# A graph transformer layer on one core: first counting loop ahead of the statistics, context times output weights as one product, softmax scaling by ScalarE, outputs stored in 112 and 13 rows

**Profiler page.** How to read it: one execution, slowest core, us unless ns; L and a number is a source line. 1 busy time by engine, 2 the same in 40 slices (tenths; PEclk the granted TensorE clock), 3 DMA queues, 4 the chain that set the end, 5 groups by cost and what they waited for, 6 DMA issues and landing times.

```text
span 1951.9 us, 28998 instructions
## 1 busy us (share of the span) xinstructions
PE 1901.1 (97%) x8749; PEld 1532.1 (78%) x8749; DVE 1583.6 (81%) x2090; ACT 587.9 (30%) x670; POOL 727.2 (37%) x329
## 2 busy tenths in 40 slices
PE   5999988999999999999999999999999999999998
PEld 5988777777777777777777777777777777777777
DVE  6855777988888888888888888888888888888886
ACT  3242335223323232232332222332323223233221
POOL 1125545433333333333333333333333333333330
PEclk9989999999999999999999999999999999999999
DMA  4111211222222222222222222222222222222211
GB/s 148 44 30 62 81 44 43 86 85 77 86 86 84 78 85 86 86 86 86 86 78 84 80 81 85 77 86 86 85 77 85 86 86 86 86 86 78 83 58 44
DMA packets 46805, 153.46 MB, mean 79 GB/s; under 512 B 5384, under 2 KB 5509, under 8 KB 46396
## 3 DMA queue, kind: packets, MB, share of 16 engines
q1 hardware_dynamic: 46780, 153.13, 24.3%
HBM read 151.83 MB, written 1.28 MB: 78 GB/s over the span
## 4 chain that ended last, share of the span: by engine, by line
PE 93%; DVE 4%; DMA 1%; issue 1%; ACT 1%; POOL 0%; SPq 0%; DVEq 0%; ACTq 0%
PE psum L1406 29%; PE psum L1405 29%; PE psum L1407 29%; PE psum L1466 2%; PE psum L1615 2%; DMA xm<-x 1%; PE psum L1427 1%; DMA h<-x 0%; DVE bn L978 0%; DVE attn L1304 0%; DVE h L1250 0%; DVE h L1253 0%; DVE r_lo L953 0%; DVE h L988 0%; POOL w_lo L582 0%
## 5 line engine op out<-in xcount | busy, mean ns | idle before, releaser
L1355 DVE SCALAR_TENSOR_TENSOR h<-psum,attn,h 125x512 f32<-125x512 f32 x819 | 606.1, 747 | 230.6 <-PE psum L1407 227.8
L1405 PE MATMUL psum<-w_hi,r_hi 128*125 128x512 f32 x1626 | 644.2, 396 | 6.8 <-DVE h L1322 4.5
L1406 PE MATMUL psum<-w_hi,r_lo 128*125 128x512 f32 x1626 | 645.6, 397 | 0.0
L1407 PE MATMUL psum<-w_lo,r_hi 128*125 128x512 f32 x1626 | 644.0, 396 | 0.0
L661 POOL TENSOR_TENSOR t_all<-raw 128x1024 f32<-128x1024 f32 x126 | 306.2, 2430 | 798.6 <-DVE unit_lo L953 676.6
L1405 PEld LDWEIGHTS psum<-w_hi,r_hi 128*125 128x125 f32 x1626 | 303.8, 187 | 86.1 <-issue 4.9
L1406 PEld LDWEIGHTS psum<-w_hi,r_lo 128*125 128x125 f32 x1626 | 302.7, 186 | 76.0
L1407 PEld LDWEIGHTS psum<-w_lo,r_hi 128*125 128x125 f32 x1626 | 302.2, 186 | 76.3
L1406 PE MATMUL psum<-unit_hi,r_lo 128*125 128x512 f32 x882 | 350.5, 397 | 0.0
L1405 PE MATMUL psum<-unit_hi,r_hi 128*125 128x512 f32 x882 | 349.7, 396 | 0.0
L1407 PE MATMUL psum<-unit_lo,r_hi 128*125 128x512 f32 x882 | 348.6, 395 | 0.0
(11 more groups left out here) (197 smaller groups left out, 1230.0 us busy)
## 6 DMA issues: line engine op xcount, KB each, us to landing
raw<-L_ffn_value_weight SPq DMA_DIRECT2D x252, 512.0 KB, 3.7
raw<-L_mix_w_qkv SPq DMA_DIRECT2D x3, 1024.0 KB, 10.6
raw<-L_gnn_Wr_t SPq DMA_DIRECT2D x3, 1024.0 KB, 9.9
raw<-L_gnn_Wl_t SPq DMA_DIRECT2D x3, 1024.0 KB, 6.3
raw<-L_ffn_value_weight SPq DMA_DIRECT2D x2, 1024.0 KB, 4.8
xm<-x SPq DMA_DIRECT2D x1, 1250.0 KB
out<-xm SPq DMA_DIRECT2D x5, 250.0 KB
h<-x SPq DMA_DIRECT2D x1, 1120.0 KB
```

The source lines that it names most:

```text
L1355: dve.scalar_tensor_tensor(out=h[:, t, :], in0=bank_at(PAIR_BANK[name])[0:TP, :], scalar=weight(p, kind, t), in1=h[:, t, :], op0=ALU.mult, ...
L1405: pe.matmul(dest, lhs[0], rhs[0], start=start, stop=False, **more)
L1406: pe.matmul(dest, lhs[1], rhs[0], start=False, stop=False, **more)
L1407: return pe.matmul(dest, lhs[0], rhs[1], start=False, stop=stop, **more)
```

**Timings so far.**

| | us |
|---|---|
| median of 3 runs | 1953.78 |
| the profiled execution, its time | 1954.02 |
| the profiled execution, its span | 1951.9 |
| TensorE busy | 1901.1 (97%) |
| VectorE busy | 1583.6 (81%) |
| ScalarE busy | 587.9 (30%) |
| GpSimd busy | 727.2 (37%) |
| waits of TensorE from 0 to 460 us, the longest | 13.8, for ScalarE's normalized rows |

**Reference program.**

```python
xn = layernorm(x)                                   # x: 625 nodes x 512
# graph part, three times: mean over neighbours (10,625 edges), two 512x512 products, norm, PReLU
agg = segment_sum(h[src], dst, 625) / maximum(cnt, 1)
h = prelu(layernorm(residual + agg @ Wl.T + bl + h @ Wr.T) * g + b)
# linear attention: 8 heads of 64
q, k, v = split(rmsnorm(xn) * w @ w_qkv, 3)         # k, v with 8 memory slots appended
q = softmax(q, over the 64 channels) * 64 ** -0.5
k = softmax(k, over nodes)
context = einsum('bhdn,bhen->bhde', k, v)
mix = rmsnorm(einsum('bhde,bhdn->bhen', context, q) @ w_out + b_out)
x = x + h + mix
# 128 experts, all of them for every node
attn = softmax(scales / (distance(layernorm(x), positions) + 0.1))      # 625 x 128
x = x + einsum('btn,btd,nde->bte', attn, layernorm(x), value_w) @ out_W.T + out_b
```

**Modification.** Four things. VectorE's one-hot loop of block 0 and TensorE's count of block 0 come ahead of the statistics of x and of the first transposes, each later block one place earlier; ScalarE splits the k and v weights and loads the square root's table ahead of the standard deviations. The context of two heads is multiplied by its rows of the output weights (four products of 512 columns, "cw"), and q by the result; the context times q (eight products, "oTa" and "oTb") goes. The context is computed transposed and in four parts between the q projections, and its softmax factor is applied where cw is read. In the experts' softmax ScalarE, not VectorE, multiplies by the reciprocal sums and scales the first expert's result; GpSimd adds the two weights of a pair. Each of the five stores is two transfers, of 112 and of 13 rows.

```diff
 # jobs and their banks
-    mix += [("q", 0), ("q", 1), ("q", 2), ("q", 3), ("ctx", 0), ("hT", 0, 0), ("hT", 0, 1), ("qT", 0),
-            ("qT", 1), ("qT", 2), ("q", 4)]
-    mix += [("oTa", j) for j in range(J)] + [("hT", 0, 2), ("qT", 3), ("qT", 4), ("hT", 0, 3)]
-    mix += [("oTb", j) for j in range(J)] + [("hT", 0, 4)]
+    mix += [("q", i) for i in range(T)] + [("ctx", 0), ("qT", 0), ("qT", 1)]
+    mix += [("cw", j) for j in range(J)]
+    mix += [("qT", 2), ("qT", 3), ("hT", 0, 0), ("hT", 0, 1), ("qT", 4), ("hT", 0, 2), ("hT", 0, 3), ("hT", 0, 4)]
 ...
 # SyncE, the end
-                sp.dma_start(out[t * TP:(t + 1) * TP, :], xm[:, t, :]).then_inc(stored, 16)
+                for at in (slice(0, 112), slice(112, TP)):
+                    sp.dma_start(out[t * TP + at.start:t * TP + at.stop, :], xm[at, t, :]).then_inc(stored, 16)
 ...
 # GpSimd
+                if name == "T2":
+                    pool.wait_ge(attn_ready, T)
+                    pool.tensor_tensor(attn_both[:, :, :], attn_pairs[:, :, 0, :], attn_pairs[:, :, 1, :], ALU.add)\
+                        .then_inc(pair_attn, 1)
 ...
+            def mixed(i):
+                pool.wait_ge(mo_scaled, i + 1)
+                pool.tensor_tensor(xm[:, i, :], xm[:, i, :], mo_tmp(i), ALU.add).then_inc(xm_ready, 1)
+
+            pool.wait_ge(x_again, 16)
+            mixed(0)
+            mixed(1)
+            h_lo(0, 0)
+            h_lo(0, 1)
+            mixed(2)
 ...
 # ScalarE
+            act.activation(root_eps[:, :], ln_eps[:, :], ACT.Sqrt)
+            split_stage(stage_k)
+            split_stage(stage_v)
+            adj_hi_of(0)
             act.wait_ge(var_ready, T)
 ...
+            act.wait_ge(bank_full, after("ctx", 0))
+            act.wait_ge(pads_ready, 6)
+            for half in range(2):
+                at = slice(C * half, C * half + C)
+                ins = act.activation(ctx_hl[0][at, :, at], ctx_psum[at, :, at], ACT.Copy)
+            ins.then_inc(ctx_hi_ready, 1)
+            q_turned_hi(0)
+            q_turned_hi(1)
+            for j in range(J):
+                act.wait_ge(bank_full, after("cw", j))
+                act.activation(cw[0][:, j, :], bank("cw", j), ACT.Copy, scale=k_rsum[:, j:j + 1])\
+                   .then_inc(hi_ready, 1)
 ...
+            for i in range(T - 1):
+                mo_rms(i)
+            act.wait_ge(bank_full, after("mo", T - 1))
             for i in range(T):
-                mo_rms(i)
+                h_hi(0, i)
+            mo_rms(T - 1)
 ...
+            act.wait_ge(exps_ready, T)
+            act.wait_ge(a_rsum_ready, 1)
+            for t in range(T):
+                act.activation(attn_t[:, t, :], attn_t[:, t, :], ACT.Copy, scale=a_sum[:, t:t + 1])\
+                   .then_inc(attn_ready, 1)
+            for t in range(T):
+                act.wait_ge(attn_ready, t + 1)
+                act.activation(h[:, t, :], h[:, t, :], ACT.Copy, scale=attn_t[:, t, 0:1]).then_inc(first_scaled, 1)
+            act.activation(attn_minus[:, :, :], attn_pairs[:, :, 0, :], ACT.Copy, scale=-1.0).then_inc(pair_attn, 1)
 ...
 # VectorE
+            onehot_loop(0)
             dve.wait_ge(x_loaded, 32)
             for i in range(T):
                 x_stats(i)
+            adj_lo_of(0)
 ...
-            onehot_loop(0)
+            onehot_loop(1)
             xr_lo(0, 2)
-            adj_lo_of(0)
             xr_lo(2, 2)
             xr_lo(4, 1)
-            onehot_loop(1)
+            adj_lo_of(1)
+            onehot_loop(2)
 ...
-            dve.wait_ge(exps_ready, T)
-            link(dve.reciprocal(a_sum[:, :], a_sum[:, :]))
-            for t in range(T):
-                ins = dve.tensor_scalar(attn_t[:, t, :], attn_t[:, t, :], a_sum[:, t:t + 1], None, ALU.mult)
-            link(ins)
-            pairs = attn_t[:, 1:4:2, :].rearrange("p a (n e) -> p a e n", e=2)
-            dve.tensor_tensor(attn_both[:, :, :], pairs[:, :, 0, :], pairs[:, :, 1, :], ALU.add)\
-               .then_inc(pair_attn, 1)
-            dve.tensor_scalar(attn_minus[:, :, :], pairs[:, :, 0, :], -1.0, None, ALU.mult).then_inc(pair_attn, 1)
 ...
-                dve.tensor_scalar(h[:, t, :], h[:, t, :], attn_t[:, t, 0:1], None, ALU.mult)\
-                   .then_inc(tile_free, 1)
 ...
 # TensorE
+            count_block(0)
             turn_xr(0)
             turn_xr(1)
-            count_block(0)
+            count_block(1)
 ...
-            turn_h(0)
-            turn_h(1)
-            turn_q(0)
-            turn_q(1)
-            turn_q(2)
-            project(("q", 4), 4, stage_q, xr_c)
-            pe.wait_ge(ctx_split, 1)
-            attend("oTa", slice(0, SA), 2)
-            turn_h(2)
-            turn_q(3)
-            turn_q(4)
-            turn_h(3)
-            attend("oTb", slice(SA, TT), T - 1)
-            turn_h(4)
+            start_job(("ctx", 0))
+            context(0)
+            project(("q", 2), 2, stage_q, xr_c)
+            context(1)
+            project(("q", 3), 3, stage_q, xr_c)
+            context(2)
+            project(("q", 4), 4, stage_q, xr_c)
+            context(3).then_inc(bank_full, 1)
+            turn_q(0)
+            turn_q(1)
+            pe.wait_ge(bank_free, after("ctx", 0))
+            pe.wait_ge(stage_split, stage_o + 1)
+            for j in range(J):
+                context_weights(j)
+            turn_q(2)
+            turn_q(3)
+            turn_h(0)
+            turn_h(1)
+            turn_q(4)
+            for i in range(2, T):
+                turn_h(i)
 ...
             for i in range(T):
-                pe.wait_ge(bank_free, after("oTa" if i < 3 else "oTb", J - 1))
-                project(("mo", i), i, stage_o, o_c)
+                pe.wait_ge(bank_free, after("cw", J - 1))
+                pe.wait_ge(bank_free, after("qT", i))
+                tile_product(start_job(("mo", i))[0:TP, :], q_c, i, cw).then_inc(bank_full, 1)
```

More of the change, by code:

```diff
@@ L153, in after @@
         return JOB[name] + 1
-    SPLIT = [n for n in JOBS if n[0] in ("xrT", "v", "kN", "qT", "oTa", "oTb", "hT", "x2T")]
+    SPLIT = [n for n in JOBS if n[0] in ("xrT", "v", "kN", "qT", "cw", "hT", "x2T")]
     def hi_after(*name):
@@ L237, in gps_kernel @@
             for n in range(2))
+        attn_pairs = attn_t[:, 1:4:2, :].rearrange("p a (n e) -> p a e n", e=2)
         h = sb("h", [TP, T, D])
@@ L253, in gps_kernel @@
         kn_r, q_c, h_r = rows(1), cols(1), rows(1)
-        o_c = cols(0)
+        cw = [a[:, 0:J * D].rearrange("p (j n) -> p j n", j=J) for a in R[0]]
         acc_c = cols(1)
@@ L269, in gps_kernel @@
         ln_eps = sb("ln_eps", [TP, 1])
+        root_eps = sb("root_eps", [TP, 1])
         a_col = sb("a_col", [128, 1])
@@ L325, in bank @@
             return bank_at(BANK[JOB[name]])
+        ctx_psum = bank("ctx", 0).rearrange("p (j e) -> p j e", j=J)
         def transposed(b):
@@ L448, in gps_kernel @@
         exps_ready = sem("exps_ready")
+        a_rsum_ready = sem("a_rsum_ready")
+        attn_ready = sem("attn_ready")
+        first_scaled = sem("first_scaled")
         tile_full = sem("tile_full")
@@ L577, in _ @@
                     pool.memset(pads.bitcast(F32), 0.0).then_inc(pads_ready, 1)
+            for a in ctx_hl:
+                pool.memset(a[:, :, :].bitcast(F32), 0.0).then_inc(pads_ready, 1)
             def split_stage(s):
@@ L605, in _ @@
             split_stage(stage_k)
[L606 to L613, removed]
+            pool.wait_ge(counted, 2)
+            split_stage(stage_v)
             pool.wait_ge(counted, T)
@@ L619, in _ @@
             split_stage(stage_r(0))
[L621 to L629, removed]
+            def mixed(i):
[8 more added lines that the diff above has]
+            for i in range(2, T):
+                h_lo(0, i)
+            mixed(3)
+            mixed(4)
             split_stage(stage_l(0))
@@ L773, in _ @@
             xr_hi(0, 2)
-            split_stage(stage_k)
-            adj_hi_of(0)
             xr_hi(2, 2)
             xr_hi(4, 1)
+            adj_hi_of(1)
             for i in range(T):
@@ L780, in _ @@
                                bias=xr_apply[:, 1, i:i + 1]).then_inc(xn_ready, 1)
-            split_stage(stage_v)
             act.wait_ge(mem_loaded, 32)
-            adj_hi_of(1)
+            adj_hi_of(2)
             k_exp_of(0)
-            adj_hi_of(2)
+            adj_hi_of(3)
             k_exp_of(1)
-            adj_hi_of(3)
+            adj_hi_of(4)
             k_exp_of(2)
+            k_exp_of(3)
             split_stage(stage_q)
             hi_of(("v", 0), v_r[0][:, 0, :], bank("v", 0)[0:TP, :])
-            adj_hi_of(4)
-            k_exp_of(3)
             for i in range(1, T):
@@ L807, in q_turned_hi @@
                 hi_of_tile(("qT", i), i, q_c)
-            for i in range(4):
+            for i in range(T):
                 q_exp(i)
-            act.wait_ge(bank_free, after("ctx", 0))
-            act.activation(ctx_hl[0][:, :, :], ctx_f, ACT.Copy).then_inc(ctx_hi_ready, 1)
```

(155 more changed lines are left out.)

8 lines of the change are left out of this document (3 added, 5 removed).

**After the run.** Run time went down by 0.67%.

| | before | after |
|---|---|---|
| median | 1953.51 us (4 runs) | 1939.81 us (4 runs, 1939.11 to 1941.65) |
| ratio, 95% interval | | 0.9933 [0.9921, 0.9944] |
| profiled execution, time and span | 1954.02, 1951.9 us | 1941.65, 1939.8 us |
| TensorE busy | 1901.1 us | 1899.0 us |
| VectorE busy | 1583.6 us | 1566.9 us |

The kernel is 13.7 us faster. The profiled execution of after was the slowest of its four, so the traces show 12.1 us. The table says when TensorE reaches seven points of the two traces, then when the last addition (VectorE's) and the span end, and how far ahead the changed kernel is there; the last column is the gain of each stretch alone.

What follows compares the result with a forecast made beforehand. TensorE, busy for 97% of the span, was taken to bound the kernel. Start 9, mix (attention) 6, softmax 6 and end (stores) 1 summed to 22 us, so about 1932; 1933 us was forecast, range 1923 to 1944.

Steps and rivals of the forecast that it cites:

- The start: Before the first transposes: first counting loop fills idle time of TensorE and VectorE; one block of 9.6 us goes, 9 counted.
- The push of the statistics: At the start on VectorE: the first loop runs past the landing of x and delays the statistics by about 4 us.
- ScalarE's wait for the v weights: At the start, ahead of the standard deviations: it may add 1 to 2 us.
- The attention: Contexts between wide q projections keep full clock, 2 us there and about that in transposes; fewer product columns and splits: 6 us.
- The reload of x: Slower case: reload holds the fourth output tile's eviction and graph sums; with ScalarE's v-weights wait about 1960 us; slower 0.02.
- The softmax: Experts' softmax, 331 to 344 us: ScalarE takes VectorE's 7.33 us multiplication; 4.5 us idle goes, backlog shrinks: 6 us.
- The stores: After the last addition, 4.3 us to the span's end: the split store saves perhaps 1 us.

**Why the prediction came out within its range, and what it missed at the start.**

The prediction said 1933 us (1923 to 1944); the kernel takes 1939.8, 13.7 us less than before where 20.5 were forecast. The range held, the sum did not: its four terms come to 22 us. The main cause of the gain is two places where TensorE's path got shorter: the experts' softmax, worth 5.4 us because VectorE no longer makes its factors, and the attention ahead of its output products, worth 5.95 us up to there, more than half of it clock by an estimate. The main cause of the missing part is the early counting loop, sized at 9 us and worth 3.2.

- **The start: counted as 9 us, measured 3.2.** The failed sentence is that the second loop would start "at about the time the first one did". The push of the statistics was seen (4 us, and 1 to 2 for the v weights), but then not carried on to the second loop. The first loop ran on VectorE from 8.96 to 17.2 us, 2.6 us of waiting for TensorE's bank ahead of it, though x had landed at about 11 us. The statistics began 6.3 us later than before, not 4. TensorE's first transposes came 5.95 us later, the second block's one-hots began at 25.35 us and not at 22.12, the block took 10.7 us instead of 9.6, and the first k product came 4.06 us later. Against that one block less stood in the later row, worth 7.3 us there and not 9.6. The start alone on the old kernel began the next stage 3.9 us earlier and was 1 us faster by the medians, which isn't clear of noise.
- **ScalarE's wait for the v weights**, counted as 1 to 2 us, cost nothing: it was done with them at 18.4 us and waited for the statistics until 21.4 us.
- **The attention: 6 us counted, 5.95 found up to the first output product.** The contexts between wide projections ran at the full clock, where the old row of narrow products had a granted clock of 0.81 between 112 and 123 us. Part of the half clock only moved: between 121 and 131 us 0.83 was granted, where the kernel before had 0.62 between 123 and 131 us. An estimate from these rows: the clock cost 0.19 of 10.8 and 0.38 of 8 us before, 5.1 us in all, and 0.17 of 10 us after, 1.7; so 3.4 of the 5.95 us are clock. TensorE's waits on this way fell from 3.8 to 1.9 us, which is 1.9 more, and the rest is the shorter products. With the old attention put back in the changed kernel this way was 8.7 us longer, and the median time 1944.98 us. But its clock was 0.65 over 15 us of contexts, and the one of its five runs with a mean clock as high as the changed kernel's (0.992) took 1940.00 us. So what the new attention gives in the end may be mostly clock; one run doesn't show it.
- **The reload of x** stood in the prediction only as the way to a slower kernel; as a term of the sum it was missing. It did hold the eviction of the fourth output tile: VectorE waited 6.5 us for it and TensorE's stage from the first output product to the first sums' end took 37.2 us instead of 34.7. With the reload cut in 112 and 13 rows the kernel took 1937.3 us, and this stage was 2.9 us shorter. The reload is issued when the last q tile is turned, and in the new order GpSimd's first additions to x stand ahead of the low parts of h that covered it before.
- **The softmax: 6 us counted, 5.4 found.** TensorE's wait of 4.5 us fell to 0.6. With the factors back on VectorE the kernel took 1945.2 us and the wait was 4.4 us again. VectorE was rid of 12 us of work but lost 4.4 of them: GpSimd's sums now ran beside its two low parts of weights, which took 6.78 us together instead of 2.35. The 7.33 us that the prediction took for the multiplication were for the most part such a loss too: GpSimd's sums ran beside them, and right behind these sums VectorE multiplied five tiles four times as wide in 2.06 us. ScalarE made the five in 1.57 us. Whether another order on VectorE alone would have gained as much, no run shows.
- **The stores: 1 us counted, 1.6 found**, from 4.3 to 2.7 us behind the last addition. No run took this part alone; the five other kernels with split stores have 2.7 to 3.0, and the kernel with only the start changed, whose stores are whole, has 4.4.
- **The graph layers**, which the diff doesn't touch, took 2.3 us more in the profiled execution, and no term of the sum has them. 1.4 of it is in a stretch in which the clock was granted at 0.66 (1.00 at the same time before); of the five traces with the new attention only two have it. The rest is not chance of one execution: the layers take 0.7 to 2.3 us more than before in all five, and at most 0.1 more in the two other traces with the old attention. So about 1 us goes with the new attention; by what way, no run shows.

What stays open: why the changed start alone, put on the old kernel, has a group of runs 4 us slower at a lower mean clock, what the new attention is worth at an equal clock, and how much of the start's small gain is TensorE's clock. It was granted at 0.56 between 20 and 30 us of the changed kernel, behind 6.4 us in which TensorE stood still; with products of zeros in 3 of these 6.4 us the clock fell as before and the time stayed (1940.5 us).

The Trainium skill, SBUF — State Buffer, section "SBUF: two separate sides", says that VectorE and GpSimd share a pair of ports: when a VectorE instruction needs both of its ports (in a two-port mode, or with two inputs in SBUF against a GpSimd instruction that reads SBUF), the one that started first holds the pair for its whole instruction and the other stands blocked. By that rule, a one-hot in such a mode that meets GpSimd's subtraction should end just after it, and the trace of the kernel with the old counting order agrees: the subtraction ended at 53.31 us, the one-hot (2.48 us instead of 0.38) at 53.50. That the one-hot ran in such a mode is not shown.

The Trainium skill, DMA: Bandwidth & Descriptors, section "Why a DMA increments its semaphore by 16 and not by 1", says that a transfer uses the largest number of engines up to 16 that divides the slowest dimension of both its sides. By that rule 125 rows go over 5 engines and 112 over 16. The traces agree: during the last store, the mean busy share of the 16 DMA engines was 0.32 at 104 GB/s with 125 rows (1949.2 to 1950.8 us of the kernel before; 5 of 16 is 0.31) and 0.73 at 223 GB/s with 112 and 13 (1938.1 to 1939.1 us of the changed one), and the span ends 1.6 us sooner behind the last addition.

**What to carry to other kernels.**

Work moved into an idle gap is paid for by whatever it pushes back: follow the push through to the next stage's start before counting the moved work as gained, and price it by what it costs where it stood, not by its longest instance. When a stage gets shorter, list the transfers that are issued at its end; one that was just hidden turns into a wait. Undo one part at a time, but look in its trace for what the remaining parts do in the old order, and at the clock of each of its runs: here one such kernel was 2 us behind even the old one at the start's end, and another lost or kept 5 us with its clock. Before a long instruction is moved to another engine, look at what runs beside it: its duration may hold a wait.

**What the runs showed of the hardware.**

- A transfer of 625 rows of 2 KB to 125 partitions held back the 1 MB issued behind it, which took 18.7 us to land; with 112 and 13 partitions it took 9.5.
- A 125x640 comparison on VectorE took 2.48 us instead of 0.38 beside a GpSimd subtraction, a 128x1024 subtraction 3.4 instead of 1.2 us beside GpSimd's sums, and a 125x128 multiplication 1.5 us beside them, where one of 125x512 right behind them took 0.4.
- 64 x 64 contexts in groups of 15 products of 128 columns between products of 512 columns kept the full clock (1.00 over 18 us); all in a row they had 0.81 over 10.8 us in the kernel before and 0.65 over 15 us in another.
- The same kernel spread by 7 us (1950.4 to 1957.6 us, 12 runs of the kernel before), and the spans follow the mean granted clock: 1948.4 us at 0.992, 1955.5 us at 0.988. Changes of 1 to 2 us can't be told from medians here, only from the points of the traces.
